# One-hots of the adjacency build laid out with the nodes innermost

### What is the reference?

```python
x = _layernorm(x + _L0_gnn_ref(x, src, dst, edge_type_8, ...))    # typed messages, GRU
x = _layernorm(x + _L1_gnn_ref(x, edge_attr_13, src, dst, ...))   # edge network, GRU, 2 repeats
x = _layernorm(x + _L2_gnn_ref(x, ..., edge_index, edge_type_8))  # relational conv, twice
x = _layernorm(x + _L3_gnn_ref(x, ..., edge_index))               # GCN

def gcn_layer(h, W, b):
    h = h @ W
    msg = norm[:, None] * h[row]
    agg = jax.ops.segment_sum(msg, col, num_segments=N)
    return agg + b
```

### What does the change do?

The two one-hots of a half were stored node by node with the 12 items innermost (a matmul read them at a stride of 12 elements). They now lie item by item with the nodes innermost, so each matmul reads contiguous weights and columns. The compare writes them in that order: the row of node numbers is one row of 128, broadcast over the items, and the key of an item is broadcast along the innermost axis. The counts in PSUM and their eviction are as before.

```diff
-        hot_p = [tmp_all[...].bitcast(bf16).rearrange("p (n i) -> p n i", i=SUB)
+        hot_p = [tmp_all[...].bitcast(bf16).rearrange("p (i n) -> p i n", i=SUB)
...
-        hot_d = [tmp_all[...].bitcast(bf16).rearrange("p (n i) -> p n i", i=SUB)
+        hot_d = [tmp_all[...].bitcast(bf16).rearrange("p (i n) -> p i n", i=SUB)
...
-        upto = prod[...].rearrange("p a b c -> p (a b c)")[:, 0:P * SUB // 2].bitcast(bf16).rearrange(
-            "p (n i) -> p n i", i=SUB)
+        upto = prod[...].rearrange("p a b c -> p (a b c)")[:, 0:P // 2].bitcast(bf16)
...
-                    pool.iota(upto, pattern=[[1, P], [0, SUB]], base=0, channel_multiplier=0,
+                    pool.iota(upto, pattern=[[1, P]], base=0, channel_multiplier=0,
...
-                    m = nc.tensor.matmul(fill_ps[:, i, :], hot_p[k][:, :, i0 + i], hot_d[k][:, :, i0 + i],
+                    m = nc.tensor.matmul(fill_ps[:, i, :], hot_p[k][:, i0 + i, :], hot_d[k][:, i0 + i, :],
...
-                    n = o.shape[1]
-                    i = V.tensor_tensor(o, upto[:, 0:n, :],
-                                        item_keys[:, at, a, k * SUB:(k + 1) * SUB].broadcast_to([P, n, SUB]), ALU.is_equal)
+                    n = o.shape[2]
+                    i = V.tensor_tensor(o, upto[:, 0:n].unsqueeze(1).broadcast_to([P, SUB, n]),
+                                        item_keys[:, at, a, k * SUB:(k + 1) * SUB].rearrange("p b i -> p (b i)").unsqueeze(
+                                            2).broadcast_to([P, SUB, n]), ALU.is_equal)
```

More of the change, by code:

```diff
@@ L249, in build @@
         item_off = lin_all[:, 0:NK * (TAB + F)].rearrange("p (k e) -> p k e", k=NK)[:, :, 0:CE]
-        hot_p = [tmp_all[:, 1518 * k:1518 * k + P * SUB // 2].bitcast(bf16).rearrange("p (n i) -> p n i", i=SUB)
+        hot_p = [tmp_all[:, 1518 * k:1518 * k + P * SUB // 2].bitcast(bf16).rearrange("p (i n) -> p i n", i=SUB)
                  for k in range(2)]
-        hot_d = [tmp_all[:, 1518 * k + P * SUB // 2:1518 * (k + 1)].bitcast(bf16).rearrange("p (n i) -> p n i", i=SUB)
+        hot_d = [tmp_all[:, 1518 * k + P * SUB // 2:1518 * (k + 1)].bitcast(bf16).rearrange("p (i n) -> p i n", i=SUB)
                  for k in range(2)]
-        upto = prod[:, :, :, :].rearrange("p a b c -> p (a b c)")[:, 0:P * SUB // 2].bitcast(bf16).rearrange(
-            "p (n i) -> p n i", i=SUB)
+        upto = prod[:, :, :, :].rearrange("p a b c -> p (a b c)")[:, 0:P // 2].bitcast(bf16)
         staged = [attr2[:, 1, 1024:1024 + Q * D * BI // 2].bitcast(bf16), ends_all[:, 0:Q * D * BI // 2].bitcast(bf16)]
```

### Where does the old version spend its time?

One profiled execution on the slowest core, in us unless ns is written; L12 is line 12 of the kernel. 1 busy time (PEld: TensorE's weight loads), 2 busy tenths in 40 slices (PEclk: granted clock), 3 DMA queues, 4 the chain that ended last, 5 costly groups with the idle time before them and its releaser, 6 DMA issues.

```text
span 4459.7 us, 92238 instructions
## 1 busy us (share of the span) xinstructions
PE 3581.7 (80%) x33723; PEld 2952.2 (66%) x33723; DVE 2753.6 (62%) x4359; ACT 699.9 (16%) x1305; POOL 2494.0 (56%) x2285
## 2 busy tenths in 40 slices
PE   5878777588888488888557998985989895779987
PEld 4777776577777377777456887875878785334443
DVE  5777776699999779999855555543555553221112
ACT  1222222000000000000012333331333332000000
POOL 3888887577777577777635555555555555000000
PEclk9888887599999699999768999996999997879979
DMA  2343343132232123232121222222222224744445
GB/s 81 112 121 111 113 117 99 30 78 79 75 81 76 27 74 80 76 81 75 34 63 56 82 81 87 77 74 52 77 86 82 83 84 152 277 182 173 176 162 212
DMA packets 223334, 438.90 MB, mean 98 GB/s; under 512 B 77434, under 2 KB 156990, under 8 KB 223240
## 3 DMA queue, kind: packets, MB, share of 16 engines
q1 hardware_dynamic: 127813, 413.58, 27.0%
q0 software_dynamic: 73152, 21.24, 4.6%
q10 hardware_dynamic: 22275, 2.77, 0.4%
HBM read 302.34 MB, written 134.90 MB: 98 GB/s over the span
## 4 chain that ended last, share of the span: by engine, by line
PE 45%; POOL 22%; issue 14%; DVE 13%; DMA 3%; DVEq 1%; SPq 1%; ACT 1%; POOLq 0%; ACTq 0%
POOL rows L659 19%; PE ps L926 14%; PE ps L1109 10%; PE ps L941 8%; PE ps L981 4%; POOL ends L684 3%; PE ps L971 2%; DVE tmp L1234 2%; DVE msg L1258 2%; PE ps L863 2%; PE ps L920 2%; DVE msg L1265 2%; DVE hot_src L1568 1%; PE ps L1091 1%; DMA rows<-table,slot 1%
## 5 line engine op out<-in xcount | busy, mean ns | idle before, releaser
L659 POOL DMA_INDIRECT rows<-tableR,slot x1156 | 1372.7, 1187 | 837.6 <-DVE slot L1194 359.2
L926 PE MATMUL ps<-x,hot_src 125*128 125x128 bf16 (+1 forms) x17748 | 1485.8, 240 | 0.0
L926 PEld LDWEIGHTS ps<-x,hot_src 125*128 125x128 fp8e4 x17748 | 1339.1, 104 | 36.8
L659 POOL DMA_INDIRECT rows<-table,slot x952 | 910.1, 956 | 363.9 <-issue 299.1
L1210 DVE TENSOR_REDUCE rows<-ps 128x32 f32<-128x288 f32 (+1 forms) x816 | 421.3, 517 | 781.2 <-PE ps L926 768.9
L997 PE MATMUL ps<-wn,attr 97*128 97x256 bf16 x4896 | 619.7, 278 | 174.8 <-DVE prod L1258 153.9
L920 PE MATMUL ps<-away,code 128*128 128x144 bf16 x1972 | 485.3, 246 | 218.0 <-DVE hot_src L1568 132.8
L997 PEld LDWEIGHTS ps<-wn,attr 97*128 97x128 bf16 x4896 | 468.3, 99 | 274.1 <-issue 211.2
L1109 PE MATMUL ps<-wide,xs 125*48 125x480 bf16 (+2 forms) x1500 | 458.1, 465 | 74.9 <-DVEq L1731 74.9
L941 PE MATMUL ps<-tmp 128*128 128x125 bf16 x1440 | 383.6, 401 | 114.0 <-DVE tmp L1234 114.0
L920 PEld LDWEIGHTS ps<-away,code 128*128 128x128 fp8e4 x1972 | 220.7, 112 | 269.4 <-issue 229.7
(11 more groups left out here) (299 smaller groups left out, 3501.3 us busy)
## 6 DMA issues: line engine op xcount, KB each, us to landing
wide<-adj SPq DMA_DIRECT2D x45, 3000.0 KB, 10.3
hot_src<-hots SPq DMA_DIRECT2D x68, 624.0 KB
attr<-hiddens SPq DMA_DIRECT2D x68, 576.0 KB
sums<-flat SPq DMA_DIRECT2D x170, 192.0 KB, 1.9
hot_src<-hots SPq DMA_DIRECT2D x68, 480.0 KB
hots<-hot_src SPq DMA_DIRECT2D x34, 768.0 KB, 3.7
adj<-attr SPq DMA_DIRECT2D x30, 750.0 KB, 3.3
adj<-ends SPq DMA_DIRECT2D x30, 750.0 KB, 3.2
```

The costliest lines, as they stand in the source:

```text
L659: pool.indirect_dma_start(out=rows[h][:, c, 0:p.width], out_offset=None, in_=p.table[:, :], in_offset=bass.IndirectOffsetOnAxis(ap=slot[h] ...
L926: i = nc.tensor.matmul(o[:, c, :, q0:q0 + qn], hot_src[h][0:PN, at:at + P], x3[:, d, j, :, q0:q0 + qn], start=False, stop=(j == 2 and d == ...
```

### How fast was the old version?

| | |
|---|---|
| time, median of 3 | 4468.01 us (4467.26 to 4468.28) |
| the profiled execution | 4461.45 us, span 4459.7 us |
| PE busy, whole span | 3581.7 us (80%) |
| DVE busy | 2753.6 us (62%) |
| POOL busy | 2494.0 us (56%) |
| ACT busy | 699.9 us (16%) |
| chain that ended last | PE 45%, POOL 22%, issue 14%, DVE 13% |
| counting matmuls L941 in that chain | 8% |
| compares L1234 in that chain | 2% |

### Did it help?

The edit cost 1.4% of the run time.

The changed kernel takes 4533.91 us, median of 4 runs (4521.45 to 4541.28), against 4468.15 us for the kernel before (median of 4): ratio 1.014, interval 1.0112 to 1.0168, so 66 us slower. The profiled execution has a span of 4519.7 us. The build, from the first compare to the start of the last, took 1352 us before (2367.1 to 3719.5) and 1410 us after.

What follows compares the result with a forecast made beforehand. TensorE, waiting for VectorE's one-hots, was taken to set the block time. Shorter matmuls (about 200 us less), slower compares and a new stall summed to about -12 us; +60 us of clock led to 4515 us, range 4400 to 4600.

Steps and rivals of the forecast that it cites:

- What bounds the build: In passes 3 and 4 TensorE sets a block's 20.1 us, waiting 1.9 us per block for VectorE's one-hots.
- The gain of the matmuls: Four counting matmuls per group, read contiguously, take 0.55 us less: 3.3 us per block, about 200 us in all.
- The compare at 1.7 us: Each one-hot compare, its key broadcast innermost, goes from 934 ns to 1.7 us: 1.6 us more per pair.
- Two stalls: TensorE's waits per block: the first pair adds 1.6 us to an existing stall, the second makes a new 1.5 us stall.
- The clock: After the longer first stall, TensorE's half clock outlasts it and loses 1 us per block, +60 us.
- the forecast's sum: Per block, before the clock: -3.3 + 1.6 + 1.5, or -0.2 us; about -12 us in all.

### Why was the prediction nearly right in the total and wrong in the size of two terms?

Forecast were 4515 us (4400 to 4600) and slower at 0.6; measured were 4533.91 us, 66 us slower. The main cause is the compare that makes the one-hots: with the key broadcast along the innermost axis (step 0) it takes 1.72 us instead of 0.93 us, TensorE waits for it, and behind the waits its clock is at a half for about 5 us of a block, which costs 150 us. With the compares of the changed kernel at 0.93 us again, on flat keys and with wrong counts, the kernel took 4233.65 us: 300 us hang on them, more than the 237 us by which that kernel is faster than the one before.

- **What bounds the build: right.** TensorE, and the one-hots that it waits for: 114.0 us of waiting before, 260.0 us after. (The 20.1 us taken for a block are those of a block at full clock; with those in which the clock falls the mean is 20.5 us.)
- **The gain of the matmuls, forecast 200 us: right in the sum.** The prediction took 0.55 us off each group of four. The trace shows 0.67 us where nothing is waited for (group step 2.81 to 2.14 us), 240 us in 360 groups, but TensorE now idles 20 us ahead of the picks, where it idled 0.2 us. The run with fast compares came out 237 us under the kernel before; 20 us of that are shorter waits (114.0 to 94.0 us), and some is clock, 1.00 in the first half of its build against 0.97. A block without its wait and at full clock takes about 18.1 us before and 14.8 us in that run: some 3.4 us, or 200 us in 60 blocks, an estimate from the two traces. The old reads had a step of 24 bytes. The Trainium skill, page "SBUF — State Buffer", section "Door 1: The DMA port swizzle", says that SBUF works in lines of 16 bytes and that an access which crosses to a new line pays. By that each of the old reads paid; the trace agrees, 402 to 219 ns a matmul and 148 to 98 ns a weight load.
- **The compare at 1.7 us: right.** It came from the histogram's compare of the same pattern (1752 ns) and measured 1724 ns. That the step, not the layout, does it is shown by the old kernel with its node numbers read at a step of 0: 1726 ns, 4673.04 us. The Trainium skill, page "VectorE: DVE Perf Modes", section "What auto-detection actually checks", asks for 16-bit operands with a step of 1 or -1 before two elements go through in a cycle; the trace agrees, 1.8 times the time at a step of 0.
- **Two stalls, forecast 3.1 us more a block, 186 us: mechanism right, too large.** The first was forecast at 3.5 us and came at 3.2 us on average; that TensorE idles 0.3 us a block ahead of the picks, and so comes later to this wait, would account for it but was not run apart. The second was forecast at 1.5 us and came so in three blocks of four; in the fourth, where TensorE has worked at half clock for some 10 us and comes late, it is 0.5 us. The waits grew by 146 us (260.0 - 114.0).
- **The clock, forecast 1 us a block, 60 us: the step that failed, by size.** The prediction had seen in pass 0 that the half clock outlasts a stall by some 4 us (nearly 5 us in the trace), which would cost some 2 us a block, and put down 1 us without a reason. With 40 matmuls of no use in the first wait, and compares as slow as in the change, the kernel took 4384.36 us: the half clock costs 150 us, 2.5 us a block. The trace agrees: a granted clock of 0.88 is half clock for 24% of the time, about 5 us of a 21.4 us block, nearly all of it work, and half of 5 us is lost. This mean hides two kinds of block: in most the half clock holds for some 3 us, but in one of four for some 10 us (2651 to 2661 us of the trace after), which the prediction did not have. At 0.97 the kernel before lost 0.6 us a block in the same way, some 36 us, so that the change added some 114 us (an estimate).

That the total came within 19 us is luck: stalls reckoned 40 us too long offset a clock reckoned some 54 us too cheap. Forecast were -200 + 186 + 60 us, and the traces and runs give about -200 + 146 + 114 us, or 60 of the 66 us measured. Without the clock the kernel would have been not 12 us faster than before, as the forecast's sum had it, but 87 us (4384.36 against 4470.95 us); against a kernel before that lost no clock either it would still be some 50 us faster, by estimate. So the clock decided the sign.

What stays open: how the other 150 us split between the two stalls. The second pair is worth 101 us by the run in which only the first was made fast (4334.5 against 4233.65 us), but its stall is 1.5 us in every block there and 1.2 us on average in the changed kernel. Why the half clock holds for 3 us behind most stalls and for 10 us behind every fourth was not run apart either.

### What carries over to other kernels?

When a layout is turned for one engine, look at what it does to the steps of the engine that writes it: here the reader's side came out 237 us ahead, and the writer's step of 0 took 300 us away. Price a compare or a copy by an instruction in the same trace with the same pattern of steps, not by the one that it replaces. The stalls of some 3 us here cost their own length and then 3 to 10 us of work at half the clock: read the granted clock in single microseconds behind stalls of about the expected length, in several blocks, and count that time in full.

### What did the runs show that was not expected?

The half clock cost about as much as all the rest that the slow compares cost, 150 us each. Filling the first wait with 40 useless matmuls (2.37 us of some 3 us) made a kernel with slow compares 2% faster than the kernel before. And the granted clock did not simply follow the length of the stalls: with first stalls of about 2.9 to 3.5 us the changed kernel had 0.88, while the old layout with a step of 0, with stalls of 3.3 to 3.7 us, had 0.93 (2420 to 2840 us). With both pairs of compares fast, stalls of up to 1.8 us left 1.00 in that stretch, and stalls of up to 1.9 us left 0.96 later (3100 to 3490 us).
